# Gates from the square root of their sum, unread TensorE products in the first waits, and down products of rounded parts in eight units of the second layer

### What does this kernel compute?

```python
x = x + 0.5 * ffn0(_ln(x))      # phase 0, "F0"
x = x + attn0(_ln(x))           # phase 1, "A0"
x = x + 0.5 * ffn0(_ln(x))      # phase 2, "F0"
x = x + 0.5 * ffn1(_ln(x))      # phase 3, "F1"
x = x + attn1(_ln(x))           # phase 4, "A1"
x = x + 0.5 * ffn1(_ln(x))      # phase 5, "F1"

def ffn0(t):                    # 8 experts of 512, two chosen, and a shared one
    probs = softmax(t @ router_w.T)
    topk_p, topk_i = top_k(probs, 2)
    w = topk_p / maximum(topk_p.sum(-1), 1e-9)
    y = square(relu(t @ shared_fc.T)) @ shared_proj.T
    for e in range(8):
        y += square(relu(t @ w_fc[e].T)) @ w_proj[e].T * combine(w, topk_i)[:, e]
    return y

def ffn1(t):                    # 64 experts of 64, eight chosen, and a shared one
    aff = t @ centroids.T
    cw = weights of the top 8 of (aff + biases), sigmoid(aff) over its sum
    y = silu(t @ Ws_up) @ Ws_down
    for e in range(64):
        y += silu(t @ W_up[e]) @ W_down[e] * cw[:, e]
    return y
```

### What does the change do?

1. F0's gates. The two chosen experts are marked by replacing the two largest logits and comparing, instead of by indices; the exponential is taken of half the logits, and the gate (root of the chosen weight) is that exponential times the power -1/2 of the sum of its squares. The steps on VectorE go from 17 to 9; GpSimd still takes the power. In the first item ScalarE takes the exponential before it rounds weight piece 2, VectorE splits the router before it makes `xtlo`, and piece 1's low part is made while GpSimd takes the power.
2. `keep_warm(n)` issues n bf16 products of 128x128 by 128x256 into bank 7, which nobody reads: 14 before the first transposes, 4 behind them, 6 ahead of the first transposes of `xe` and 8 behind them.
3. F1's units 0 to 6 and 16: h is rounded on ScalarE (`hhi`), its rest is made on VectorE, for unit 6 on GpSimd (`hlo`), and the down product is three passes over rounded parts instead of one in f32. Units 7 to 15 keep the f32 product. The weights of w1, up and down, now come through the staging buffers in 11 pieces instead of 6, and the f32 down weights of units 7 to 15 are then read again from DRAM over their own rounded parts.

```diff
 LAST = len(PHASES) - 1
+POOL_LO = (6, 7, 9, 10)
+WHOLE = (7, 8, 9, 10, 11, 12, 13, 14, 15)
 def takes(kind, c):
+    if kind == "F1" and c in WHOLE:
+        return dict(act="act", h="dve")
     if kind == "F1":
-        return dict(act="act", h="dve")
+        return dict(act="act", h="dve", hi="act", lo="pool" if c in POOL_LO else "dve")
...
 GATE_ACT = {("F0", "F0"): 12, ("F0", "F1"): 12, ("F1", "F1"): 11, ("A0", "F0"): 18, ("A1", "F1"): 17}
-GATE_SQRT = {("F0", "F0"): 13, ("A0", "F0"): 20}
+GATE_SQRT = {("F0", "F0"): 13, ("A0", "F0"): 19}
 GATE_DVE = {
-    ("F0", "F0"): {11: (1, 2), 12: (3, 4, 5, 6, 7, 8, 9, 10), 13: (11, 12, 13, 14), 14: (15, 16, 17)},
+    ("F0", "F0"): {11: (1, 2), 12: (3, 4, 5), 13: (6, 7, 8), 14: (9,)},
     ("F0", "F1"): {11: (1, 2), 12: (3, 4), 13: (5, 6, 7, 8), 14: (9, 10, 11), 15: (12, 13, 14, 15)},
     ("F1", "F1"): {11: (1, 2, 3), 12: (4, 5, 6, 7), 13: (8, 9, 10, 11), 14: (12, 13, 14, 15)},
-    ("A0", "F0"): {17: (1, 2), 18: (3, 4, 5), 19: (6, 7, 8, 9, 10), 20: (11, 12, 13, 14), 21: (15, 16, 17)},
+    ("A0", "F0"): {17: (1, 2), 18: (3, 4, 5), 19: (6, 7, 8), 20: (9,)},
...
         r = region_b()
-        w1hi = place("w1hi", [P, NC1, P], F32R, r)
-        w1lo = place("w1lo", [P, NC1, P], F32R, r)
-        w1d = place("w1d", [P, NC1, D], F32, r)
+        w1hi = place("w1hi", [P, NC1, 256], F32R, r)
+        w1lo = place("w1lo", [P, NC1, 256], F32R, r)
+        w1d = place("w1d", [P, NC1, 256], F32, region_b())
...
         spreads = [place(f"spread{i}", [P, 2 * N], F32, r) for i in range(4)]
+        hhi = place("hhi", [P, RING, 2 * N], F32R, region_d())
         xe = place("xe", [P, 2, 2, BT, D], F32, region_e())
+        h_f = place("h_f", [P, HR, 2 * N], F32)
+        hlo = place("hlo", [P, RING, 2 * N], F32R)
...
             return t[:].rearrange("p c k -> p (c k)")
-        P0 = add_pieces(w0_in, flat(w0hi), flat(w0lo), UP0, lambda n: (0, 0, -1 if n < STAGES else 3 * n - 10))
+        P0 = add_pieces(w0_in, flat(w0hi), flat(w0lo), UP0, lambda n: (0, 0, -1 if n < 3 else max(1, 3 * n - 10)))
         PA0 = add_pieces(wqkv_in, wqkv_hi[:], wqkv_lo[:], even(3 * HEADS * DH0), lambda n: (0, 1, 3 + 3 * n))
-        P1 = add_pieces(w1_in, flat(w1hi), flat(w1lo), even(NC1 * P),
-                        lambda n: (2, (3 + 5 * n) // NU0, (3 + 5 * n) % NU0))
+        P1 = add_pieces(w1_in, flat(w1hi), flat(w1lo), even(NC1 * 256),
+                        lambda n: (2, (3 + 5 * n // 2) // NU0, (3 + 5 * n // 2) % NU0))
...
             sp.dma_start(sel[:], sel_in[0:96, 0:2048].rearrange("p (c k) -> p c k", c=16)).then_inc(dma_const, 16)
-            for i in range(P0[1], P1[0]):
+            for i in range(P0[1], len(pieces)):
                 piece_in(i)
-            for i in range(P1[0], P1[0] + 3):
-                piece_in(i)
-            sp.wait_ge(y_done.sem, y_done.at(2, 0, 0))
-            sp.dma_start(flat(w1d), w1d_in).then_inc(dma_w1d, 16)
-            for i in range(P1[0] + 3, len(pieces)):
-                piece_in(i)
+            sp.wait_ge(w_lo, P1[1])
+            for c in WHOLE:
+                sp.dma_start(w1d[:, 2 * c - 1:2 * c + 1, P:2 * P],
+                             w1_in.rearrange("p (c k) -> p c k", k=256)[:, 2 * c - 1:2 * c + 1, P:2 * P]).then_inc(dma_w1d, 16)
...
             def sqrt_of(ph, it):
-                pool.wait_ge(gate_dve.sem, gate_dve.at(ph, it, 10))
-                nc.gpsimd.tensor_tensor(g_sq[:].rearrange("p t k -> p (t k)"), g_w[:].rearrange("p t k -> p (t k)"),
-                                        phalf[:], ALU.pow).then_inc(gate_sqrt.sem, 1)
+                pool.wait_ge(gate_dve.sem, gate_dve.at(ph, it, 8))
+                nc.gpsimd.tensor_tensor(g_s[:, 1, :], g_s[:, 0, :], nhalf[:], ALU.pow).then_inc(gate_sqrt.sem, 1)
...
                 ins.then_inc(xe_ready.sem, 1)
+            def parts_of_unit(ph, it, c):
+                g, n = slot(ph, it, c), width(ph, c)
+                h, hi, lo = h_f[:, g % HR, 0:n], hhi[:, g % RING, 0:n], hlo[:, g % RING, 0:n]
+                if TAKES[g].get("lo") == "pool":
+                    pool.wait_ge(*hi_made.at(g))
+                    nc.gpsimd.tensor_tensor(lo, h, hi.bitcast(F32), ALU.subtract).then_inc(lo_made.by(g), 1)
...
                     act.wait_ge(gate_dve.sem, gate_dve.at(ph, it, 2))
-                    nc.scalar.activation(g_x[:], g_e[:], ACT.Exp).then_inc(gate_exp.sem, 1)
+                    nc.scalar.activation(g_x[:], g_e[:], ACT.Exp, scale=0.5).then_inc(gate_exp.sem, 1)
...
                 nc.scalar.activation(h0[:, g % RING, :], r_f[:, g % RR, :], ACT.Square).then_inc(h_made.by(g), 1)
+            def hi_of(ph, it, c):
+                g, n = slot(ph, it, c), width(ph, c)
+                act.wait_ge(*h_made.at(g))
+                if down_done.past(ph, it, c + 1 - RING):
+                    act.wait_ge(down_done.sem, down_done.at(ph, it, c + 1 - RING))
+                nc.scalar.activation(hhi[:, g % RING, 0:n], h_f[:, g % HR, 0:n], ACT.Copy).then_inc(hi_made.by(g), 1)
...
                         cwt_of(ph, it)
+                    if c >= 1 and c - 1 not in WHOLE:
+                        hi_of(ph, it, c - 1)
                     prepare(ph, it, c)
                     if attention_behind(ph, it):
                         if c == 0:
                             act.wait_ge(dma_a1, 64)
                         for name, i in A1.early_at(c):
                             job_act(ph + 1, A1, 0, name, i)
+                hi_of(ph, it, NU1 - 1)
...
             xt_hi_of(0, 0, MISC)
-            pieces_hi(0, 0, -1)
+            piece_hi(0)
             gate_act_of(0, 0)
+            piece_hi(2)
...
                 elif k == 3:
+                    dve.wait_ge(warm_made, 2)
+                elif k == 6:
                     dve.wait_ge(gate_exp.sem, gate_exp.at(ph, it, 1))
-                elif k == 15:
+                elif k == 9:
                     dve.wait_ge(gate_sqrt.sem, gate_sqrt.at(ph, it, 1))
                 if step.past(ph, it, k - 1):
                     dve.wait_ge(step.sem, step.at(ph, it, k - 1))
                 lg = bank[MISC][:, 0:BT * 2 * E0].rearrange("p (t s e) -> p t e s", t=BT, s=2)
-                top, total, inv, den, denc, dinv = (g_s[:, i, :] for i in range(6))
+                den, root = g_s[:, 0, :], g_s[:, 1, :]
                 if k == 1:
                     nc.vector.tensor_reduce(g_l[:], lg, AX_X, ALU.add).then_inc(logits_read.sem, 1)
                     dve.wait_ge(logits_read.sem, logits_read.at(ph, it, 1))
-                    ins = nc.vector.tensor_reduce(top, g_l[:], AX_X, ALU.max)
+                    for j in range(BT):
+                        ins = nc.vector.max(g_mx[:, j, :], g_l[:, j, :])
                 elif k == 2:
-                    ins = nc.vector.tensor_tensor(g_e[:], g_l[:], bc(top, E0), ALU.subtract)
+                    ins = nc.vector.tensor_tensor(g_e[:], g_l[:], bc(g_mx[:, :, 0], E0), ALU.subtract)
                 elif k == 3:
-                    ins = nc.vector.tensor_reduce(total, g_x[:], AX_X, ALU.add)
+                    ins = nc.vector.tensor_copy(g_top[:, :, 0:2], g_mx[:, :, 0:2])
                 elif k == 4:
-                    ins = nc.vector.reciprocal(inv, total)
+                    for j in range(BT):
+                        ins = nc.vector.match_replace(g_rep[:, j, :], g_top[:, j, :], g_l[:, j, :], -3e38)
                 elif k == 5:
-                    ins = nc.vector.tensor_tensor(g_p[:], g_x[:], bc(inv, E0), ALU.mult)
+                    ins = nc.vector.tensor_tensor(g_m[:], g_l[:], g_rep[:], ALU.not_equal)
                 elif k == 6:
-                    for j in range(BT):
-                        ins = nc.vector.max(g_mx[:, j, :], g_p[:, j, :])
+                    ins = nc.vector.tensor_tensor(g_p[:], g_x[:], g_m[:], ALU.mult)
                 elif k == 7:
-                    ins = nc.vector.tensor_tensor(den, g_mx[:, :, 0], g_mx[:, :, 1], ALU.add)
+                    ins = nc.vector.tensor_tensor(g_q[:], g_p[:], g_p[:], ALU.mult)
                 elif k == 8:
-                    ins = nc.vector.tensor_scalar(denc, den, 1e-9, None, ALU.max)
+                    ins = nc.vector.tensor_reduce(den, g_q[:], AX_X, ALU.add)
                 elif k == 9:
-                    ins = nc.vector.reciprocal(dinv, denc)
-                elif k == 10:
-                    ins = nc.vector.tensor_tensor(g_w[:], g_mx[:, :, 0:2], bc(dinv, 2), ALU.mult)
-                elif k == 11:
-                    for j in range(BT):
-                        ins = nc.vector.max_index(g_ix[:, j, :], g_mx[:, j, :], g_p[:, j, :])
-                elif k == 12:
-                    ins = nc.vector.tensor_copy(g_if[:], g_ix[:, :, 0:2])
-                elif k == 13:
-                    ins = nc.vector.tensor_tensor(g_m[:, 0], iota8.unsqueeze(1).broadcast_to([P, BT, E0]),
-                                                  bc(g_if[:, :, 0], E0), ALU.is_equal)
-                elif k == 14:
```

(85 more changed lines are left out.)

### What does the profiler show before the change?

How to read it: one execution, slowest core, us unless ns; L and a number is a source line. 1 busy time by engine, 2 the same in 40 slices (tenths; PEclk the granted TensorE clock), 3 DMA queues, 4 the chain that set the end, 5 groups by cost and what they waited for, 6 DMA issues and landing times.

```text
span 394.7 us, 7552 instructions; the slowest of 8 cores (390.5 to 394.7 us)
## 1 busy us (share of the span) xinstructions
PE 364.9 (92%) x2520; PEld 314.1 (80%) x2520; DVE 198.9 (50%) x772; ACT 254.1 (64%) x635; POOL 97.7 (25%) x209
## 2 busy tenths in 40 slices
PE   3399999999999987999999999999699989999996
PEld 2299999986776767999899999998476657899995
DVE  4642325027566471452352674644868865565441
ACT  2488888758777456988887364443869865364341
POOL 2630403005444352332200200010647750000000
PEclk9999999999999999999999999999879998999999
DMA  7992013000000004511001832630000000631620
GB/s 149 303 257 85 2 40 81 0 2 1 2 2 1 2 0 139 164 26 55 0 2 21 199 82 72 140 65 0 1 2 3 2 1 8 186 82 41 169 79 13
DMA packets 13641, 24.49 MB, mean 62 GB/s; under 512 B 1985, under 2 KB 5442, under 8 KB 13474
## 3 DMA queue, kind: packets, MB, share of 16 engines
q1 hardware_dynamic: 13602, 24.01, 22.9%
HBM read 23.48 MB, written 0.52 MB: 61 GB/s over the span
## 4 chain that ended last, share of the span: by engine, by line
PE 81%; DVE 6%; ACT 4%; issue 3%; POOL 3%; DMA 2%; SPq 1%; ACTq 0%; DVEq 0%; POOLq 0%
PE bank L1433 30%; PE bank L1320 11%; PE bank L1321 10%; PE bank L1322 10%; PE bank L1657 4%; PE bank L1680 4%; PE bank L1623 3%; PE bank L1646 2%; PE bank L1367 2%; DVE masked L1224 2%; DMA stage<-in_w 2%; PE bank L1648 2%; PE bank L1529 2%; ACT probs L891 2%; PE bank L1682 1%
## 5 line engine op out<-in xcount | busy, mean ns | idle before, releaser
L796 ACT ACTIVATE r_f<-bank 128x512 f32<-128x512 f32 (+1 forms) x140 | 82.1, 588 | 67.9 <-PE bank L1322 66.1
L1433 PE MATMUL bank<-h,w0d 128*128 128x256 f32 x288 | 74.1, 379 | 0.4 <-ACT acc_sb L746 0.4
L1433 PE MATMUL bank<-h,w1d 128*128 128x256 f32 x264 | 67.2, 380 | 0.0
L891 ACT ACTIVATE probs<-masked,negmax 128x128 f32<-128x128 f32 (+1 forms) x128 | 53.5, 421 | 19.4 <-DVE negmax L1224 18.9
L719 POOL TENSOR_SCALAR probs<-probs,rsums 128x128 f32<-128x128 f32 (+1 forms) x128 | 50.7, 410 | 44.7 <-DVE rsums L1238 44.4
L1224 DVE CUSTOM_DVE_ANT_0 masked<-bank,consts 128x128 f32<-128x128 f32 (+1 forms) x128 | 36.0, 318 | 49.6 <-PE bank L1648 48.5
L1433 PEld LDWEIGHTS bank<-h,w0d 128*128 128x128 f32 x288 | 49.1, 189 | 4.7 <-ACT h L804 0.8
L1320 PE MATMUL bank<-xehi,w0hi 128*128 128x256 f32 x128 | 46.5, 364 | 2.9 <-DVE xelo L1147 2.9
L1433 PEld LDWEIGHTS bank<-h,w1d 128*128 128x128 f32 x264 | 45.7, 190 | 4.2
L1320 PE MATMUL bank<-xthi,w1hi 128*128 128x256 f32 x132 | 48.1, 364 | 0.0
L804 ACT ACTIVATE h<-r_f 128x512 f32<-128x512 f32 x72 | 45.4, 632 | 1.8
(11 more groups left out here) (156 smaller groups left out, 702.6 us busy)
## 6 DMA issues: line engine op xcount, KB each, us to landing
spread<-rows SPq DMA_DIRECT2D x40, 256.0 KB, 4.8
stage<-in_w SPq DMA_DIRECT2D x10, 384.0 KB, 6.2
w0d<-in_w0d SPq DMA_DIRECT2D x6, 384.0 KB, 7.6
w1d<-in_w1d SPq DMA_DIRECT2D x1, 2112.0 KB, 9.7
stage<-in_wqkv SPq DMA_DIRECT2D x4, 384.0 KB, 8.6
wout<-in_wout SPq DMA_DIRECT2D x1, 512.0 KB, 7.5
sel<-in_sel SPq DMA_DIRECT2D x1, 384.0 KB, 10.8
stage<-in_wa SPq DMA_DIRECT2D x1, 384.0 KB, 3.6
```

What stands on the lines that cost most here:

```text
L796: nc.scalar.activation(r_f[:, g % RR, 0:n], bank[g % UPB][:, 0:n], func).then_inc(act_made.by(g), 1)
L891: ins = nc.scalar.activation(dst, src, ACT.Exp, bias=negmax[:, u % PR, t:t + 1], scale=-1.0, accum_out=sums[:, u % PR, t:t + 1])
L1433: mm = nc.tensor.matmul(acc_of(it), wd[:, ch, :], h0[:, s % RING, cols], start=start, stop=stop)
```

### How long did it take before?

| | before |
|---|---|
| time, median of 3 runs | 396.26 us (396.01 to 396.62) |
| profiled execution, its own time | 396.52 us |
| its span on the slowest core | 394.7 us (cores: 390.5 to 394.7) |
| PE busy | 364.9 us, 92% |
| ACT busy | 254.1 us, 64% |
| DVE busy | 198.9 us, 50% |
| POOL busy | 97.7 us, 25% |
| granted TensorE clock, mean of each core | 0.987 to 0.996 |
| PE's share of the chain that ended last | 81% |

### What was predicted before the run?

The prediction took a chain of small steps, TensorE idle, to bound the start, and TensorE itself to bound F1. Gains of 5.5 + 4.5 + 0.7 = 10.7 us gave 385.6 us, between 382.5 and 389.5.

### Did it help?

The kernel now needs 0.7% less time.

| | before | after |
|---|---|---|
| time, median of 4 runs | 396.31 us | 393.54 us (393.50 to 393.74) |
| ratio to before, 95% interval | | 0.993 (0.9918 to 0.9942) |
| profiled execution, its own time | 396.52 us | 393.52 us |
| span of the slowest core | 394.7 us | 391.7 us |
| PE busy | 364.9 us | 367.4 us |

What follows compares the result with a forecast made beforehand.

Steps and rivals of the forecast that it cites:

- 5.5 us at the start: Start: first gated product about 4 us earlier, plus 1.5 us from TensorE's higher clock; sum 5.5 us.
- 4.5 us in F1: F1, units 0 to 6 and 16: shorter down products save 5.1 us on TensorE, less 0.6 us charged for VectorE.
- 0.7 us at the turn from A0 to F0: Turn from A0 to F0: the shorter gates give about 0.7 us.
- the charge for VectorE: F1: six added subtractions of about 0.69 us overfill VectorE, but down products lag five units, so 0.6 us is charged.
- The saving of a unit: F1 units in parts: a chunk's down product falls from 0.43 to 0.34 us; the forecast per unit is 0.17 us.
- The gates: Start: dropped piece wait, eight fewer VectorE steps and shorter power operand give 3 us; with weight splits, about 4 us.
- the clock: Start, some 20 passes at the lower clock: unread products keeping TensorE's clock higher give up to 2 us, 1.5 counted.
- The power: Start, first gates: its shorter operand is counted within the estimated 3 us, with no size of its own.
- The strongest rival of the prediction: F1: VectorE and ScalarE set the pace, 28 units each some 0.4 us longer, ending at 398 us; slower: 0.03.

### Why was the prediction wrong?

The kernel went from 396.31 to 393.54 us; 385.6 had been forecast. The forecast was a sum of three gains: 5.5 us at the start, 4.5 us in F1 and 0.7 us at the turn from A0 to F0. One nearly held (5.2), one became a loss (the four F1 items together take 1.9 us longer) and one was not there, and a loss of 1.0 us in F0 was not foreseen. Against the forecast that is 6.4 us in F1, 1.0 in F0, 0.7 at the turn and 0.3 at the start, by the medians of the cores; the slowest core's time missed by 7.9.

**The main cause: F1's part costs time instead of giving it.** Put on the old kernel by itself it made it slower, 397.42 us against 395.79, ratio 1.0045 (1.0028 to 1.0061), while the start's part by itself gave 391.85 us, better than both together. TensorE's saving is real: a steady unit (six up passes and a down product) falls from 1.58 to 1.44 us. Most of it is lost at one place. In three of the four F1 items TensorE comes in unit 8 to the transposes of the next item's normalised tokens (xn), in its fixed order, and there it now stands idle for 1.19, 1.02 and 1.52 us, where the kernel before never waited. xn comes late because VectorE makes the new rests of h in the same units in which it adds x, takes the statistics and makes xn. With the rests of units 3 to 6 left out, and TensorE's passes and ScalarE's rounding kept, the wait was gone and the kernel took 389.3 us: 4.3 us less in these three items.

**The step that failed** is the charge for VectorE. The prediction had seen that VectorE would be more than full in the first units of F1, and charged 0.6 us, because the down products lag five units behind. The real charge was about 6 us: 60 chunks at 0.07 us saved 4.3 us on TensorE, and the items got 1.9 us longer (an estimate from these traces). The slack of five units belongs to the down products. The work that suffered was another instruction in the same queue, with a slack of its own: in the kernel before xn ended 6.34 us behind the start of unit 5 and TensorE took it up at 6.98, so 0.6 us of slack. In the changed kernel it ended at 7.99, while TensorE was ready for it at about 6.9. The parts of the 1.65 us are in the traces: the x add starts 0.6 us later (0.4 of it behind a rest, 0.2 because TensorE comes later to the transposes ahead of it), xn starts 0.4 us later again behind the next rests, and xn itself takes 1.58 us instead of 0.89.

**xn's own length was not in the sum at all.** GpSimd subtracts unit 6's rest in 1.27 us just then. With that subtraction on VectorE, behind xn, xn took 0.78 us, TensorE's wait fell by 0.6 to 1.0 us in each item, and the kernel took 391.6 us, faster than with GpSimd's help (393.54). The Trainium skill, "SBUF — State Buffer", section "SBUF: two separate sides", says that VectorE and GpSimd have one pair of ports in common, an exclusive lock: of a GpSimd instruction and a VectorE instruction that needs the pair, the one that starts first has it for its whole length. The trace agrees: the first of xn's two instructions, begun 0.23 us before the subtraction, took 0.34 us, and the second, begun 0.03 us behind the subtraction's start, took 1.32 us and ended 0.09 us behind its end.

**The saving of a unit was near:** 0.14 to 0.15 us measured against 0.17. The 0.17 came from a stretch of F0, where passes follow each other after 0.115 us; in F1 they do so after 0.12, and the new unit has twelve of them. But the switch into parts costs some: unit 5 of an F1 item takes 1.93 us instead of 1.70, as the copy of the accumulator now stands behind the rounding in ScalarE's queue, and unit 4 of the first item behind A1 takes 2.21 instead of 1.61, as the attention's x add stands behind a rest on VectorE. So even without any wait for xn, with the rests of units 3 to 6 left out, the four items gave only 2.4 us (0.65, 0.60, 0.35, 0.76), not 4.5.

**The start came out near the forecast, in part because two errors cancel.** 5.5 us had been put, 5.2 came. The gates gave less than thought (the first gated pass 3.2 us earlier, not 4) and the clock a little more: without the unread products the lead at unit 6 is 3.4 instead of 5.2 us, so they are worth 1.8, not 1.5. The power, from whose shorter operand something had been hoped, takes 1.08 us for 128x2 against 1.03 for 128x4; and the unread products delay the first gated pass by 0.4 us. Without them the passes take 0.21 us, the lower of TensorE's two clocks (1.2 GHz), from 16.1 to about 20.2 us on one core, and 0.12 us at the higher one (2.4 GHz) from there on; with them they take 0.12 us at once on six of the eight cores. The Trainium skill, "TensorE: Matmul & The Clock Gate", section "What's actually happening", gives 1.2 GHz as the default of an idle array; the first gated passes of the kernel before, which follow waits, agree at 0.21 to 0.22 us.

**The turn from A0 to F0 gave nothing:** 10.27 us before and after. The prediction took shorter gates for an earlier first product. But there the gated tokens are ready early; TensorE is still at the attention's output projection, 32 products over 3.81 us, and turns to the transposes (L1367) behind them, in the timeline before:

```profile
148.58 1.41 POOL L667 TENSOR_SCALAR xe<-xn,gate 128x128 f32<-128x128 f32 x4 [0.73 <-DVE gate L1081]
148.81 3.81 PE L1623 MATMUL bank<-wout,ot 128*128 128x128 f32 x32 [0.81 <-ACT ot L932]
...
152.45 0.60 PE L1367 MATMUL bank<-consts,xe 128*128 128x128 f32 x4
```

**F0's loss of 1.0 us** was in no step. It belongs to the start's part, which by itself lost the same 1.0 us there, while F1's part by itself lost none: two new small tiles push xehi, xelo and all later tiles 544 bytes on, and TensorE's passes over them follow each other after 119 instead of 116 ns. With the two tiles placed last the 1.0 us was regained, on every core. Why these addresses are slower is open; only one shift was tried.

The strongest rival of the prediction, a pace of F1 set by VectorE and ScalarE all along and 398 us, had the right engine but not the right form: the steady units kept TensorE full, and the loss came mostly at one instruction in each of three items. Its time does not follow from its own terms either: 28 units at 0.4 us, 11.2 us on top of 385.6, make 396.8 us.

### What carries over to other kernels?

When work is added to an engine off the critical path, do not ask only whether its consumers have slack: list every instruction behind it in the same queue that the bottleneck engine takes up in fixed order, and compare end times against the moment when it is wanted (here 0.6 us of slack against 1.65 us of delay). Handing a piece to GpSimd is not free for VectorE's instructions beside it; see what stands there (here 1.32 us instead of 0.34 for one of them). And a chain that is made shorter gives time only where the bottleneck engine has nothing else queued: the same gates gave 3 us at the start and nothing at the turn from A0 to F0.

### What did the runs show of the hardware that had not been expected?

- A shift of tiles by 544 bytes changes the step between float32r passes over them: 119 against 116 ns for 128x256, 1.0 us in F0, and back with the old addresses.
- Two 128x128 tensor_scalar of VectorE in a row take 1.58 us beside a GpSimd subtraction of 1.27 us, 0.78 us beside the end of a GpSimd rounding of weights, and 0.60 us with GpSimd idle.
- 32 bf16 products that nobody reads, put in the waits of the first 15 us, bring 1.8 us at the start: they delay the first gated pass by 0.4 us, and nearly all passes behind it take 0.12 us instead of 0.21.
